# Two attention layers on eight cores: wider runs, full bias rows, column tiles and a last product in halves

## Chip, cores and metric

The kernel runs on the eight cores of one Trainium2 chip. The batch of 32 sequences is cut into four sequences a core; the cores share nothing. The metric is the time of one execution on the device, in microseconds, on the slowest core. TensorE is the engine for matrix products, VectorE, ScalarE and GpSimd are the three engines for elementwise work, and SP (SyncE) issues most of the DMAs.

## What is computed

Two conditional attention layers follow each other; each is given 32 sequences of 128 rows and 512 features, 16 heads of 32 features, and a condition of 1024 numbers a sequence. All is fp32. Cut to what matters:

```python
# layer 0, linear attention
xn = layernorm(x) * norm_scale + norm_bias
q, k, v = xn @ Wq + bq, xn @ Wk + bk, xn @ Wv + bv
k = where(mask, -inf, k);  v = where(mask, 0, v)
q = softmax(q over the 32 features of a head);  k = softmax(k over the 128 rows)
attn = einsum('bhse,bhsd->bhed', k, v);  y = einsum('bhtd,bhed->bhte', q, attn)
# layer 1, softmax attention: scores q.k over the rows, softmax, times v
# both layers end in
scale, shift = split(silu(cond) @ emb_W + emb_b)
h = layernorm(y) * norm_w + norm_b;  h = h * (1 + scale) + shift
x = x + silu(h) @ out_W + out_b
```

## The kernel before

A core's four sequences are two pairs, and a pair in one layer is a unit: units 0 and 1 are layer 0, units 2 and 3 are layer 1. Every engine has one list of instructions written out by hand, and semaphores tie the lists together; there is no planner. Most 512-wide products are done in three parts: an operand is split into an upper part that the fast fp32r format holds (`w_hi`, `xT_hi`, `u_hi`) and the rest (`w_lo`, `xT_lo`, `u_lo`), and upper times upper, upper times lower and lower times upper are added up in PSUM. So a product of 512 inner elements and 512 columns is twelve matmuls.

Weights and the condition's matrices come as 32 pieces of 512 KB (`stream`) through a ring of five places (`raw`). SP issues the load of a piece when the piece five places ahead has been used (`load`, L341); spreads and stores stand in the same queue of SP.

The parts that the change touches:

- *Bias rows of q in layer 0.* A bias is added by one more matmul: `pick_q`, which has ones in its first 33 rows, times `rows`, in which row 0 holds the upper part of the bias and row 32 the rest. `bias_row` (L856) uses 64 partitions of both. The other 64 partitions of `rows[:, 0]` hold the offsets of layer 1's masks; ScalarE (`rows_upper`, `offsets_upper`) and VectorE (`rows_parts`, `offsets`, `offset_parts`) form them later, in steps of their own.
- *v times k in layer 0* (`v_times_k`, L981). For each chunk of four heads one 128 by 128 product of v and the exponentials of k is formed in fp32. Only the four 32 by 32 blocks on its diagonal are read afterwards (`attn_blocks`, `last_attn_blocks`).
- *Spreads in layer 1.* The scores of four heads are one product whose moving operand has, for head j of four, the data of that head in partitions 32j to 32j+31 and zeros elsewhere. ScalarE clears these tiles early (`clear_wide`, L668), and for each pair four DMAs fill `k_wide` from `kT` (`spread_k`, L350) and four fill `q_wide` from `qT` (`spread_q`, L359). `rough` (L1107, L1109) forms scores that only serve to find each row's maximum, `scores` (L1127) the real ones.
- *The last output product* (`out_rows`, L1038 and L1043) forms the 512 columns of the last sequence's output, `out_add` (L1498) adds the residual in one instruction, and SP stores the 128 rows of 2 KB (`store`, L365).

On the engines' lists, TensorE's order in layer 0 is k, q, then v with the embedding's products (`embed`, L1059) laced in between, the transposes, v times k, and the next pair's k and q with the first pair's attention between them.

Of the kernel before, what the change touches and what calls it, by code (L numbers as in the profile page):

```python
# [97 lines left out]
def build():  # L98
# [14 lines left out]
    with ExitStack() as ctx:  # L113
# [56 lines left out]
        k_wide = sb("k_wide", [P, C, 2, HC, T], F32R)  # L170
# [28 lines left out]
        q_wide = sb("q_wide", [P, 2, C, 2, HC, T], F32R)  # L199
# [137 lines left out]
        def _(sp):  # L337
# [24 lines left out]
            def store(u):  # L362
                for s in range(2):
                    sp.wait_ge(out_read, 2 * u + s + 1)
                    sp.dma_start(out_dram[pair(u)][:, s], res[:, pair(u), s]).then_inc(stored, 16)  # L365
# [21 lines left out]
            store(2)  # L387
            store(3)
            sp.wait_ge(stored, 16 * SEQS)
# [122 lines left out]
        def _(act):  # L512
# [152 lines left out]
            def clear_wide(chunk):  # L665

                act.wait_ge(zero_set, 1)
                nc.scalar.activation(chunk.rearrange("p s h t -> p (s h t)"), zero[:].broadcast_to([P, 2 * HC * T]), ACT.Copy).then_inc(wide_cleared, 1)  # L668
# [7 lines left out]
            for c in range(C):  # L676
                clear_wide(k_wide[:, c])
# [11 lines left out]
            for c in range(C):  # L689
                clear_wide(q_wide[:, 1, c])  # L690
# [6 lines left out]
            clear_wide(q_wide[:, 0, C - 1])  # L697
# [15 lines left out]
            for c in range(C - 1):  # L713
                clear_wide(q_wide[:, 0, c])
# [81 lines left out]
        def _(pe):  # L796
# [23 lines left out]
            def by_rows(out, m, s, lhs_hi, lhs_lo, row=False):  # L820

                upper_rows(out, m, s, lhs_hi)
                return lower_rows(out, m, s, lhs_lo, row)
# [7 lines left out]
            def lower_rows(out, m, s, lhs_lo, row=False):  # L831

                for c in range(C):
                    last = nc.tensor.matmul(out, lhs_lo(c, s), w_hi[:, m, c, :], start=False, stop=(not row and c == C - 1))  # L834
                if row:
                    last = bias_row(out)
                return last

            def first_rows(out, m, s, lhs_hi, lhs_lo, row=False):
# [7 lines left out]
                for c in range(C):  # L847
                    last = nc.tensor.matmul(out, lhs_hi(c, s), w_lo[:, m, c, :], start=False, stop=(not row and c == C - 1))
                if row:
                    last = bias_row(out)  # L850
# [77 lines left out]
            def q0(p, s):  # L928
                if p == 1 and s == 0:
                    x_read(1)  # L930
                if p == 0 and s == 0:
                    first_rows(bank_b[:, s], QW, s, x_hi, x_lo, row=True).then_inc(q_done, 1)
                else:
                    by_rows(bank_b[:, s], QW, s, x_hi, x_lo, row=True).then_inc(q_done, 1)
# [92 lines left out]
            def out_rows(u, s):  # L1027
# [16 lines left out]
                last.then_inc(out_done, 1)  # L1044

# [43 lines left out]
            def rough(p, n):  # L1089
# [19 lines left out]
                nc.tensor.matmul(bank, qT[:, 0, c, s, :], k_wide[:, c, s].rearrange("p h t -> p (h t)"),  # L1109
# [7 lines left out]
            def scores(p, n):  # L1117
# [8 lines left out]
                for k, (ks, qs) in enumerate(((0, 0), (0, 1), (1, 0))):  # L1126
                    nc.tensor.matmul(bank, kT[:, ks, c, s, :], q_wide[:, qs, c, s].rearrange("p h t -> p (h t)"),  # L1127
# [155 lines left out]
            out_rows(3, 1)  # L1283

        @block.vector
        def _(dve):
# [213 lines left out]

            def read_embedding(n):
# [38 lines left out]
            def offsets():  # L1540
                dve.wait_ge(rows_in, 16)
# [4 lines left out]
            def rows_parts(part):  # L1546
# [3 lines left out]
                at = slice(0, P if part == 1 else P // 2)  # L1550
                nc.vector.scalar_tensor_tensor(out=rows[at, part], in0=rows_hi[at, part].bitcast(F32), scalar=row_is_lo[at], in1=rows_raw[at, part],
# [156 lines left out]
            out_add(3, 1)  # L1708
# [47 lines left out]
```

## Time and profile before

| | before |
|---|---|
| three runs | 178.85, 178.38, 177.23 us (median 178.38) |
| profiled execution | 176.94 us |
| its span on the slowest core (core 7) | 175.0 us; the other cores 173.5 to 174.6 us |
| TensorE busy | 167.6 us, 96% of the span |
| VectorE, ScalarE, GpSimd busy | 121.8, 87.6, 61.2 us |
| chain that ended last | TensorE 64%, VectorE 14%, DMA 7%, issue 7%, ScalarE 3%, GpSimd 2% |
| DMA packets | 12622, 23.39 MB; 7349 of them under 2 KB |

The span runs from the first to the last instruction on that core; the time of an execution also has what lies around it. A busy TensorE is not one at its peak, because matmuls overlap: an instruction that lasts 0.39 us from start to end can be followed by the next one after 0.23 us. The chain of waits shows the second number. Its shares sum up the whole span, so which engine sets the pace is read stretch by stretch.

### The profile page before, as it was taken

What the parts mean: (1) busy time and instruction counts of PE and PEld (TensorE: products, weight loads), DVE (VectorE), ACT (ScalarE), POOL (GpSimd) and SP (SyncE); (2) the same over time, 40 slices, a digit from 0 to 9 for tenths busy, and PEclk for the clock granted to TensorE, in tenths of its full rate; (3) what the DMA queues carried; (4) which work ended last, traced back from release to release, by engine and by line L of the source; (5) the groups of instructions that cost most, each with busy time, mean ns of one, the idle gap of its engine ahead of it and who ended that gap; (6) DMA issues with size and microseconds to landing.
All of it is one profiled execution on the core that took longest, in us unless ns stands there. A gap on an engine that the chain in (4) does not pass through costs nothing.

```text
span 175.0 us, 3969 instructions; the slowest of 8 cores (173.5 to 175.0 us)
## 1 busy us (share of the span) xinstructions
PE 167.6 (96%) x1256; PEld 135.2 (77%) x1256; DVE 121.8 (70%) x278; ACT 87.6 (50%) x140; POOL 61.2 (35%) x99
## 2 busy tenths in 40 slices
PE   5989999999999999899999999999999999999992
PEld 5989865878977887799596587777999776767781
DVE  5579999993789988798596497602262777508792
ACT  3859928375674455951551041864417004852540
POOL 6210098940589435081712220132223901001100
PEclk9999999999999999999999999999999999999999
DMA  4997996978433610716999960000004470000007
GB/s 116 220 318 236 301 286 193 338 257 234 170 120 122 181 59 0 193 51 182 290 226 304 189 137 0 4 0 4 4 20 100 86 155 4 0 6 2 0 0 240
DMA packets 12622, 23.39 MB, mean 134 GB/s; under 512 B 1205, under 2 KB 7349, under 8 KB 12602
## 3 DMA queue, kind: packets, MB, share of 16 engines
q1 hardware_dynamic: 12024, 22.04, 44.3%
q10 hardware_dynamic: 578, 1.10, 2.4%
q8 instruction: 10, 0.16, 0.5%
q14 instruction: 10, 0.08, 0.1%
HBM read 18.94 MB, written 1.05 MB: 114 GB/s over the span
## 4 chain that ended last, share of the span: by engine, by line
PE 64%; DVE 14%; issue 7%; DMA 7%; ACT 3%; POOL 2%; SPq 2%; DVEq 1%; ACTq 0%; POOLq 0%
PE bank_a L871 7%; PE bank_b L871 5%; PE bank_a L1127 4%; PE bank_b L1127 4%; DMA q_wide<-qT 4%; PE bank_t L1059 3%; PE bank_b L829 3%; DMA res<-x 3%; PE bank_a L829 2%; PE bank_y L1038 2%; DVE yz L1451 2%; PE bank_a L892 2%; PE bank_t L892 2%; PE bank_b L834 2%; DVE y_stats L1455 2%
## 5 line engine op out<-in xcount | busy, mean ns | idle before, releaser
L437 POOL TENSOR_TENSOR w_lo<-raw,w_hi 128x512 fp32r<-128x512 f32 x18 | 24.2, 1371 | 36.3 <-ACT w_hi L520 22.1
L520 ACT CAST w_hi<-raw 128x1024 fp32r<-128x1024 f32 x15 | 15.3, 1047 | 3.2 <-PE bank_a L883 2.3
L871 PE MATMUL bank_a<-xT_hi,w_hi 128*128 128x256 f32 x48 | 12.5, 293 | 0.2 <-issue 0.2
L639 ACT ACTIVATE prob<-bank_a,score_off 128x512 f32<-128x512 f32 x8 | 5.4, 688 | 13.6 <-PE bank_a L1131 13.6
L871 PE MATMUL bank_a<-xT_hi,w_lo 128*128 128x256 f32 x48 | 12.0, 282 | 0.0
L800 PE MATMUL bank_a<-ident 128*128 128x128 f32 x56 | 9.6, 350 | 1.9 <-POOL ident L453 1.9
L408 POOL TENSOR_TENSOR y_rstd<-y_moments,eps 128x1 f32<-128x1 f32 x8 | 1.5, 189 | 27.8 <-DVE y_moments L1460 27.8
L443 POOL TENSOR_TENSOR v<-v,cols_sb 128x512 f32<-128x512 f32 x4 | 4.2, 1041 | 19.9 <-DVE v L1390 19.9
L800 PEld LDWEIGHTS bank_a<-ident 128*128 128x128 f32 x56 | 9.2, 262 | 1.9 <-issue 1.9
L1474 DVE TENSOR_SCALAR yz<-bank_y,film 128x128 f32<-128x128 f32 x26 | 8.8, 403 | 2.6 <-PE bank_y L1005 2.5
L423 POOL TENSOR_TENSOR res<-res,wide_rows 128x512 f32<-128x512 f32 x8 | 10.5, 1342 | 0.0
L1447 DVE RECIPROCAL y_sum<-bank_y 128x16 f32<-128x16 f32 (+1 forms) x5 | 1.2, 232 | 13.3 <-PE bank_y L1168 13.3
L871 PEld LDWEIGHTS bank_a<-xT_hi,w_hi 128*128 128x128 f32 x48 | 9.1, 190 | 1.4 <-issue 1.4
L1336 DVE TENSOR_TENSOR w_lo<-raw,w_hi 128x1024 fp32r<-128x1024 f32 x7 | 9.6, 1408 | 0.0
L871 PEld LDWEIGHTS bank_a<-xT_hi,w_lo 128*128 128x128 f32 x48 | 9.1, 190 | 0.0
L1059 PE MATMUL bank_t<-raw,cond_pad 128*32 128x512 f32 x64 | 8.3, 603 | 0.0
L829 PE MATMUL bank_a<-w_hi,xT_hi 128*128 128x512 f32 x20 | 8.1, 406 | 0.0
L871 PE MATMUL bank_b<-xT_hi,w_hi 128*128 128x256 f32 x32 | 8.1, 285 | 0.0
L871 PE MATMUL bank_b<-xT_hi,w_lo 128*128 128x256 f32 x32 | 8.0, 283 | 0.0
L1127 PE MATMUL bank_a<-q_wide,kT 128*128 128x512 f32 x24 | 7.6, 424 | 0.4 <-DMA q_wide<-qT 0.4
L668 ACT ACTIVATE q_wide<-zero 128x1024 fp32r<-128x1024 f32 x8 | 7.9, 1048 | 0.0
L541 ACT ACTIVATE yz<-yz,y_shift,y_rstd 128x512 f32<-128x512 f32 x6 | 4.9, 813 | 6.0 <-POOL y_shift L415 6.0
(258 smaller groups left out, 481.9 us busy)
## 6 DMA issues: line engine op xcount, KB each, us to landing
raw<-stream SPq DMA_DIRECT2D x32, 512.0 KB, 6.8
q_wide<-qT SPq DMA_DIRECT2D x8, 256.0 KB, 5.9
wide_rows<-wide ACTq DMA_DIRECT2D x2, 512.0 KB, 5.7
k_wide<-kT SPq DMA_DIRECT2D x8, 128.0 KB, 3.8
out<-res SPq DMA_DIRECT2D x4, 256.0 KB, 2.6
res<-x SPq DMA_DIRECT2D x2, 256.0 KB, 4.2
res<-x SPq DMA_DIRECT2D x1, 512.0 KB, 10.5
cols_sb<-cols ACTq DMA_DIRECT2D x1, 46.0 KB, 3.1
```

The costliest lines, as they stand in the source:

```text
L423: nc.gpsimd.tensor_tensor(out=res[:, pair(u), s], in0=res[:, pair(u), s], in1=wide[:, 1], op=ALU.add).then_inc(res_biased, 1)
L437: nc.gpsimd.tensor_tensor(out=w_lo[:, m, 2 * h + j], in0=raw[:, slot_of(i), j * D:(j + 1) * D], in1=w_hi[:, m, 2 * h + j].bitcast(F32), op ...
L520: nc.scalar.copy(w_hi[:, m, 2 * h:2 * h + 2].rearrange("p c d -> p (c d)"), raw[:, slot_of(i)]).then_inc(w_upper, 1)
L668: nc.scalar.activation(chunk.rearrange("p s h t -> p (s h t)"), zero[:].broadcast_to([P, 2 * HC * T]), ACT.Copy).then_inc(wide_cleared, 1)
L800: nc.tensor.matmul(bank_a[:, 1, 0:P], ident[:], ident[:], start=True, stop=True)
L829: nc.tensor.matmul(out, lhs_hi(c, s), w[:, m, c, :], start=(c == 0 and w is w_hi), stop=False)
L871: return nc.tensor.matmul(out, w[:, m, c, f * P:(f + 1) * P], x[:, c].rearrange("p s t -> p (s t)"), start=start, stop=stop)
L892: nc.tensor.matmul(outs[f], w[:, KW, c, f * P:(f + 1) * P], x[:, c].rearrange("p s t -> p (s t)"), start=start, stop=False)
L1059: last = nc.tensor.matmul(bank_t[tile * DH:(tile + 1) * DH, 0], cond_pad[:, k + j, :], raw[:, slot_of(pieces[j]), h * D:(h + 1) * D], star ...
L1127: nc.tensor.matmul(bank, kT[:, ks, c, s, :], q_wide[:, qs, c, s].rearrange("p h t -> p (h t)"), start=(k == 0), stop=False)
L1336: nc.vector.tensor_tensor(out=w_lo[:, m, 2 * h:2 * h + 2].rearrange("p c d -> p (c d)"), in0=raw[:, slot_of(i)], in1=w_hi[:, m, 2 * h:2 * ...
L1474: last = nc.vector.tensor_scalar(z[:, s, c], z_bank(u, s, c), film[:, layer(u), 0, c, n:n + 1], film[:, layer(u), 1, c, n:n + 1], ALU.mult ...
```

## The change

- The wide tiles are laid out by head first, `[P, HC, C, 2, T]` for k and `[P, HC, 2, C, 2, T]` for q. A spread DMA now writes, in each partition, one run of 4 KB (k) or 8 KB (q) where it wrote runs of 512 bytes. The matmuls read the four heads of a chunk from four places. ScalarE clears by head, with as many instructions of the same size as before.
- The bias product of q uses all 128 partitions of `pick_q` and `rows`. Accordingly the first combination of `rows[:, 0]` covers all 128 partitions, the offsets are formed after it, and the second pair's bias product waits until the offsets are done.
- v times k is formed head by head: four products of 32 by 32 for each chunk, each into its own 32 partitions of PSUM, which puts it on one of four column tiles of TensorE.
- The last output product is formed in two halves of 256 columns, in two banks. VectorE adds each half by itself and SP stores each by itself.

```diff
-        k_wide = sb("k_wide", [P, C, 2, HC, T], F32R)
+        k_wide = sb("k_wide", [P, HC, C, 2, T], F32R)
-        q_wide = sb("q_wide", [P, 2, C, 2, HC, T], F32R)
+        q_wide = sb("q_wide", [P, HC, 2, C, 2, T], F32R)
...
-                    sp.dma_start(k_wide[part, :, :, j, :].bitcast(F32).rearrange("p c s t -> p (c s) t"),
-                                 kT[part, 0].bitcast(F32).rearrange("p c s t -> p (c s) t")).then_inc(k_spread_in, 16)
+                    sp.dma_start(k_wide[part, j].bitcast(F32).rearrange("p c s t -> p (c s t)"),
+                                 kT[part, 0].bitcast(F32).rearrange("p c s t -> p (c s t)")).then_inc(k_spread_in, 16)
...
-                    sp.dma_start(q_wide[part, :, :, :, j, :].bitcast(F32).rearrange("p a c s t -> p (a c s) t"),
-                                 qT[part].bitcast(F32).rearrange("p a c s t -> p (a c s) t")).then_inc(q_spread_in, 16)
+                    sp.dma_start(q_wide[part, j].bitcast(F32).rearrange("p a c s t -> p (a c s t)"),
+                                 qT[part].bitcast(F32).rearrange("p a c s t -> p (a c s t)")).then_inc(q_spread_in, 16)
...
+            def store_half(h):
+                sp.wait_ge(out_read, 2 * UNITS + h)
+                at = slice(h * D // 2, (h + 1) * D // 2)
+                sp.dma_start(out_dram[PAIRS - 1][:, 1, at], res[:, PAIRS - 1, 1, at]).then_inc(stored, 16)
...
-                at = slice(0, P if part == 1 else P // 2)
-                nc.scalar.copy(rows_hi[at, part], rows_raw[at, part]).then_inc(rows_step, 1)
+                nc.scalar.copy(rows_hi[:, part], rows_raw[:, part]).then_inc(rows_step, 1)
...
-            def bias_row(out):
+            def bias_row(out, p):
                 pe.wait_ge(picks_cleared, 4)
-                pe.wait_ge(rows_done, 2)
-                return nc.tensor.matmul(out, pick_q[0:P // 2], rows[0:P // 2, 0, :], start=False, stop=True)
+                pe.wait_ge(rows_done, 2 if p == 0 else 3)
+                return nc.tensor.matmul(out, pick_q[:], rows[:, 0, :], start=False, stop=True)
...
                 for c in range(C):
-                    last = nc.tensor.matmul(bank_y[:, s, c * P:(c + 1) * P], v0[:, s, c * P:(c + 1) * P],
-                                            kx[:, s, c * P:(c + 1) * P], start=True, stop=True)
+                    for h in range(HC):
+                        at = slice(c * P + h * DH, c * P + (h + 1) * DH)
+                        last = nc.tensor.matmul(bank_y[h * DH:(h + 1) * DH, s, at], v0[:, s, at], kx[:, s, at], start=True, stop=True)
                 last.then_inc(kv_done, 1)
...
+            def last_out_rows():
+                u, s = UNITS - 1, 1
+                for h, out in enumerate((bank_b[:, 1, 0:D // 2], bank_y[:, 0, 0:D // 2])):
+                    at = slice(h * D // 2, (h + 1) * D // 2)
+                    for c in range(C):
+                        if h == 0 and c % 2 == 0:
+                            pe.wait_ge(uhi_done, tail_count(u, s, c // 2))
+                        for w in (w_hi, w_lo):
+                            nc.tensor.matmul(out, u_hi[:, s, c, :], w[:, OW, c, at], start=(c == 0 and w is w_hi), stop=False)
+                    for c in range(C):
+                        if h == 0 and c % 2 == 0:
+                            pe.wait_ge(ulo_done, tail_count(u, s, c // 2))
+                        last = nc.tensor.matmul(out, u_lo[:, s, c, :], w_hi[:, OW, c, at], start=False, stop=(c == C - 1))
+                    last.then_inc(out_done, 1)
...
-                nc.tensor.matmul(bank, qT[:, 0, c, s, :], k_wide[:, c, s].rearrange("p h t -> p (h t)"),
+                nc.tensor.matmul(bank, qT[:, 0, c, s, :], k_wide[:, :, c, s, :],
...
-                    nc.tensor.matmul(bank, kT[:, ks, c, s, :], q_wide[:, qs, c, s].rearrange("p h t -> p (h t)"),
+                    nc.tensor.matmul(bank, kT[:, ks, c, s, :], q_wide[:, :, qs, c, s, :],
...
             def offsets():
-                dve.wait_ge(rows_in, 16)
+                dve.wait_ge(rows_step, 2)
+                dve.wait_ge(rows_done, 2)
...
-                at = slice(0, P if part == 1 else P // 2)
-                nc.vector.scalar_tensor_tensor(out=rows[at, part], in0=rows_hi[at, part].bitcast(F32), scalar=row_is_lo[at], in1=rows_raw[at, part],
+                nc.vector.scalar_tensor_tensor(out=rows[:, part], in0=rows_hi[:, part].bitcast(F32), scalar=row_is_lo[:], in1=rows_raw[:, part],
```

## Rows read from the trace of the kernel before

**Rows 1.** Busy us (instructions) by stretch and engine, then TensorE clock, DMA share, GB/s.

```profile
19.00:44.00 25.00, 25.00 (x156) 18.04 (x156) 20.58 (x47) 15.19 (x22) 14.76 (x16) 1.00 0.86 263
44.00:57.00 13.00, 13.00 (x80) 10.88 (x79) 11.12 (x30) 8.23 (x11) 10.50 (x13) 1.00 0.40 135
57.00:87.00 30.00, 28.91 (x197) 24.39 (x196) 25.14 (x51) 16.39 (x29) 12.79 (x20) 1.00 0.48 136
```

**Rows 2.** The second q spread: chain (start, us, what) and timeline.

```profile
138.83 6.17 DMA q_wide<-qT
...
143.84 1.04 PE L1005 MATMUL bank_y<-ident,yz 128*128 128x128 f32 x8
145.23 0.93 PE L1127 MATMUL bank_a<-q_wide,kT 128*128 128x512 f32 x3 [0.35 <-DMA q_wide<-qT]
```

**Rows 3.** The chain in order of time: start us, us on the chain, what.

```profile
22.10 0.43 PE bank_b L856
22.53 2.01 PE bank_b L829 x8
24.54 0.91 PE bank_b L834 x4
...
37.53 1.79 PE bank_y L981 x16
...
48.97 1.84 PE bank_b L829 x8
...
103.17 0.23 PE bank_b L1107
...
113.36 0.44 PE bank_y L1159 x16
```

**Rows 4.** Timeline of VectorE: the two combinations of the bias rows.

```profile
15.83 0.75 DVE L1551 SCALAR_TENSOR_TENSOR bias_rows<-rows_hi,row_is_lo,rows_raw 128x512 fp32r<-128x512 f32 x1
...
18.77 0.74 DVE L1551 SCALAR_TENSOR_TENSOR bias_rows<-rows_hi,row_is_lo,rows_raw 64x512 fp32r<-64x512 f32 x1
```

**Rows 5.** Two embedding products; two stream loads, each with its time to landing.

```profile
35.44 1.06 PE L1059 MATMUL bank_t<-raw,cond_pad 128*32 128x512 f32 x8
...
39.25 1.06 PE L1059 MATMUL bank_t<-raw,cond_pad 128*32 128x512 f32 x8
...
L341 SPq DMA_DIRECT2D raw<-stream x1: 387/387/387, 27.0 to 27.0; - x1
...
DMA to landing us min/median/max: 7.9/7.9/7.9
...
L341 SPq DMA_DIRECT2D raw<-stream x1: 327/327/327, 30.9 to 30.9; - x1
...
DMA to landing us min/median/max: 7.0/7.0/7.0
```

**Rows 6.** Timeline at a round of four column tiles; durations by line, ns min/median/max.

```profile
39.25 0.64 PE L1059 MATMUL bank_t<-raw,cond_pad 128*32 128x512 f32 x4
...
L1059 PE MATMUL bank_t<-raw,cond_pad x64: 592/592/617, 25.8 to 100.1; 128*32 128x512 f32 x64
L1059 PEld LDWEIGHTS bank_t<-raw,cond_pad x64: 106/108/110, 25.8 to 99.7; 128*32 128x32 f32 x64
...
L981 PEld LDWEIGHTS bank_y<-kx,v x32: 186/192/192, 37.3 to 72.5; 128*128 128x128 f32 x32
```

**Rows 7.** Timeline of VectorE shortly before 57 us.

```profile
52.84 1.46 DVE L1474 TENSOR_SCALAR yz<-bank_y,film 128x128 f32<-128x128 f32 x4 [0.19 <-PE bank_y L1005]
```

**Rows 8.** Chain, VectorE's timeline, and the last store's time to landing.

```profile
42.06 1.44 PE bank_a L871 x12
...
171.92 0.69 DVE res L1498
...
162.02 0.42 DVE L1451 TENSOR_TENSOR yz<-bank_t,y_sum 128x256 f32<-128x256 f32 x1
...
DMA to landing us min/median/max: 2.0/2.0/2.0
```

More of the change, by code:

```diff
@@ L358, in spread_q, with store @@
                     part = slice(DH * j, DH * j + DH)
[L359 to L365 removed]
+                    sp.dma_start(q_wide[part, j].bitcast(F32).rearrange("p a c s t -> p (a c s t)"),
+                                 qT[part].bitcast(F32).rearrange("p a c s t -> p (a c s t)")).then_inc(q_spread_in, 16)
+            def store(u, s):
+                sp.wait_ge(out_read, 2 * u + s + 1)
+                sp.dma_start(out_dram[pair(u)][:, s], res[:, pair(u), s]).then_inc(stored, 16)
+            def store_half(h):
+                sp.wait_ge(out_read, 2 * UNITS + h)
+                at = slice(h * D // 2, (h + 1) * D // 2)
+                sp.dma_start(out_dram[PAIRS - 1][:, 1, at], res[:, PAIRS - 1, 1, at]).then_inc(stored, 16)
             sp.dma_start(res[:, 0, 0], x_dram[0][:, 0]).then_inc(x_in[0], 16)
@@ L386, in _ @@
             spread_q(1)
-            store(2)
-            store(3)
-            sp.wait_ge(stored, 16 * SEQS)
+            store(2, 0)
+            store(2, 1)
+            store(3, 0)
+            store_half(0)
+            store_half(1)
+            sp.wait_ge(stored, 16 * (SEQS + 1))
         @block.gpsimd
@@ L675, in _ @@
             nc.scalar.activation(warm_act[:], eps[:, 0:1], ACT.Tanh)
-            for c in range(C):
-                clear_wide(k_wide[:, c])
+            for h in range(HC):
+                clear_wide(k_wide[:, h])
             act.wait_ge(cols_in, 16)
@@ L688, in _ @@
             nc.scalar.activation(cond_t[:], cols[:, COND:NCOLS], ACT.Tanh, scale=0.5).then_inc(cond_tanh_done, 1)
-            for c in range(C):
-                clear_wide(q_wide[:, 1, c])
+            for h in range(HC // 2, HC):
+                clear_wide(q_wide[:, h, 0])
+                clear_wide(q_wide[:, h, 1])
             upper(0, VW, 0)
@@ L696, in _ @@
             offsets_upper()
-            clear_wide(q_wide[:, 0, C - 1])
+            clear_wide(q_wide[:, 1, 1])
             x_norm(1, 0)
@@ L712, in _ @@
             act.wait_ge(counted, 1)
-            for c in range(C - 1):
-                clear_wide(q_wide[:, 0, c])
+            clear_wide(q_wide[:, 0, 0])
+            clear_wide(q_wide[:, 0, 1])
+            clear_wide(q_wide[:, 1, 0])
             upper(1, KW, 0)
@@ L818, in x_read, with by_rows @@
                 pe.wait_ge(x_scaled_v, 2 * u + 2)
-            def by_rows(out, m, s, lhs_hi, lhs_lo, row=False):
+            def by_rows(out, m, s, lhs_hi, lhs_lo, row=None):
                 upper_rows(out, m, s, lhs_hi)
@@ L829, in upper_rows, with lower_rows, first_rows @@
                         nc.tensor.matmul(out, lhs_hi(c, s), w[:, m, c, :], start=(c == 0 and w is w_hi), stop=False)
-            def lower_rows(out, m, s, lhs_lo, row=False):
+            def lower_rows(out, m, s, lhs_lo, row=None):
                 for c in range(C):
-                    last = nc.tensor.matmul(out, lhs_lo(c, s), w_hi[:, m, c, :], start=False, stop=(not row and c == C - 1))
-                if row:
-                    last = bias_row(out)
+                    last = nc.tensor.matmul(out, lhs_lo(c, s), w_hi[:, m, c, :], start=False, stop=(row is None and c == C - 1))
+                if row is not None:
+                    last = bias_row(out, row)
                 return last
-            def first_rows(out, m, s, lhs_hi, lhs_lo, row=False):
+            def first_rows(out, m, s, lhs_hi, lhs_lo, row=None):
                 pe.wait_ge(w_upper, UPPERS.index(PLACE["w", 0, m, 1]) + 1)
@@ L847, in first_rows @@
                 for c in range(C):
-                    last = nc.tensor.matmul(out, lhs_hi(c, s), w_lo[:, m, c, :], start=False, stop=(not row and c == C - 1))
-                if row:
-                    last = bias_row(out)
+                    last = nc.tensor.matmul(out, lhs_hi(c, s), w_lo[:, m, c, :], start=False, stop=(row is None and c == C - 1))
+                if row is not None:
+                    last = bias_row(out, row)
                 return last
-            def bias_row(out):
+            def bias_row(out, p):
                 pe.wait_ge(picks_cleared, 4)
-                pe.wait_ge(rows_done, 2)
-                return nc.tensor.matmul(out, pick_q[0:P // 2], rows[0:P // 2, 0, :], start=False, stop=True)
+                pe.wait_ge(rows_done, 2 if p == 0 else 3)
+                return nc.tensor.matmul(out, pick_q[:], rows[:, 0, :], start=False, stop=True)
             def x_hi(c, s):
@@ L1499, in out_add, with last_out_add @@
                                         op=ALU.add).then_inc(out_read, 1)
+            def last_out_add():
+                dve.wait_ge(res_biased, 2 * UNITS)
+                for h, out in enumerate((bank_b[:, 1, 0:D // 2], bank_y[:, 0, 0:D // 2])):
+                    at = slice(h * D // 2, (h + 1) * D // 2)
+                    dve.wait_ge(out_done, 2 * UNITS + h)
+                    nc.vector.tensor_tensor(out=res[:, PAIRS - 1, 1, at], in0=out, in1=res[:, PAIRS - 1, 1, at],
+                                            op=ALU.add).then_inc(out_read, 1)
             def read_embedding(n):
@@ L1707, in _ @@
             out_add(3, 0)
-            out_add(3, 1)
+            last_out_add()
     return nc
```

11 lines of the change are left out of this document (6 added, 5 removed).

## Prediction

> **What bounds the kernel now.** I read four views in this order: busy time by stretch, the chain of waits, the timelines of the engines around each edit, and the landing times of DMAs. By stretch, TensorE has no gap from 19 to 57 us, while VectorE is busy for 20.58 of the first 25 us and 11.12 of the next 13; from 57 to 87 us TensorE has gaps [rows 1]. The chain says the same: it runs on TensorE through the first two of these stretches, on VectorE, GpSimd and ScalarE (statistics, root, normalising) through the third, then on TensorE again, with a break at a DMA [rows 2], and closes with a mixed tail of twelve products, an add and a store. So an edit on TensorE counts in full before 44 us, where VectorE has caught up and waits, in part up to 57 us, and hardly from 57 to 87 us.
>
> **Bias rows.** Each of the four bias products that use 64 rows of the array takes 0.43 us in the chain, and the eight 512-wide products behind the first take 2.01 us [rows 3]. A 512-wide product of 128 rows takes 0.91/4 = 0.23 us, and eight undisturbed ones 1.84 us [rows 3]. With all 128 rows I price a bias product at 0.23 us and take the disturbance behind it as gone. First bias row: 0.20 + 0.17 = 0.37 us. Second: 0.20 us, since the column-tiled embedding product behind it breaks the stream in either version. Sum 0.57 us, on the path. The price is ScalarE's copy and VectorE's combination of the first bias part over 128 instead of 64 partitions: the combination takes 0.75 us on 128 and 0.74 us on 64 partitions [rows 4], so nothing; I give the copy, which also works along 512 elements of each partition, nothing too. The new waits of offsets() are on steps that VectorE has passed already in its own order, and the second pair's wait for the third bias step is one that VectorE meets while TensorE is still in the first pair's products. Were it late, TensorE would stand with the whole second q product behind it.
>
> The gain meets a limit at once. The third embedding product starts at 35.44 us, and the last piece of the stream that it needs was issued at 27.0 us and took 7.9 us, so it landed at 34.9 [rows 5]. From a landing to TensorE's start 0.23 us pass (q_wide lands at 138.83 + 6.17 = 145.00, its product starts at 145.23 [rows 2]). So TensorE can be early there by 35.44 - 34.9 - 0.23 = 0.3 us only. That load waits for GpSimd and for the loads ahead of it in SP's queue, not for TensorE, so I don't move it.
>
> **v times k.** The first pair's products take 1.79 us as 16 instructions (two passes of each fp32 product) [rows 3]. They become 64 of 32 columns by 32 columns, in 16 rounds of four column tiles. No row shows this shape. Lower end: a round of four 128-wide tiles takes 0.44/4 = 0.11 us [rows 3]; a quarter of the columns would give 0.028, so 0.44 us in all. Upper end: the round stays at 0.11 us, 1.76 us. I take the middle way that the weight loads suggest: a load of 32 columns takes 108 ns, one of 128 columns 192 [rows 6], so 84 ns for 96 columns, 28 ns for 32; a load and a product one after the other give 0.056 us a round, 0.9 us in all. Gain 0.9 us. The switch into column tiles is paid now ahead of the embedding product behind it and moves forward; it doesn't double. What is late next is again the stream: the fourth embedding product starts at 39.25 us, its last piece was issued at 30.9 and took 7.0, so it landed at 37.9 [rows 5]; more than 39.25 - 37.9 - 0.23 = 1.1 us cannot be used. 0.3 + 0.9 = 1.2 is cut to **1.1 us**. VectorE's copies of the blocks, the next k products and the transposed embedding follow TensorE or have slack.
>
> What the rows show is that four products on different column tiles start together: four of them end 0.64 us after the first one's start, when the longest takes 0.617 [rows 6]. The Trainium skill, "TensorE: Matmul & The Clock Gate", section "Wait — 56ns, not 53.3ns?", says that start to start never drops below about 25 ns however small the product is. By that rule, as an estimate, 64 products would take 1.6 us, and the sum below would be 1.13 instead of 1.74 us; the row speaks against it for different tiles. The mechanism is my first rival.
>
> The second pair's v times k lies in the stretch from 57 to 87 us, where the chain is on the other engines; it gains two switches of the array. Its ends are 1.3 us less and some 0.4 us more (two times the 0.20 us of a bias row's switch); I take 0, since TensorE has 1.1 us of gaps in that stretch [rows 1]. Without that cover the 0.4 us would be paid.
>
> **Bias rows three and four** save TensorE 0.20 us each and something behind them, shortly before 57 us, but VectorE follows nearly without a pause there: it waits for TensorE for 0.19 us at 52.84 [rows 7]. Between 0 and 0.19 us; I take **0.1**.
>
> **Spreads.** The same bytes go in runs of 4 and 8 KB instead of 512 bytes, in the same eight transfers a pair. The k spreads and the first q spread are waited for by nobody, so they bring nothing; SP issues them in the same order, and the stream loads behind them can only be earlier. The second q spread ends a wait: TensorE is done with the transposes at 143.84 + 1.04 = 144.88 and starts the scores at 145.23, released by that DMA [rows 2]. If the landing comes forward by 0.4 us or more, 0 to 0.35 us are won; I take **0.3**, and behind it the scores are bound by TensorE itself. The products now read four runs of 512 bytes that lie 4 or 8 KB apart. The nearest row is a product whose moving operand has four separate runs too (one row repeated for four heads): 0.23 us in the chain, like any 512-wide one [rows 3]. I take 0; my third rival prices the other end. The clearing writes the same addresses in the same order.
>
> **The last product.** Two times twelve 256-wide products, 1.44 us each [rows 8], against 1.84 + 0.91 = 2.75 us [rows 3]: 0.13 us more. The add behind it shrinks from 0.69 us to a 256-wide one, 0.42 [rows 8]: 0.27 us less. The first half's add and store run beside the second half's products; VectorE has finished the other adds by then. The last store lands 2.0 us after its issue [rows 8]; with half the bytes, and ahead of it in SP's queue a transfer issued about a microsecond before, it takes between the same (2.0) and, with nothing fixed in it, half (1.0). No row splits a landing into a fixed and a moving part, so I stay near the row itself: 0.1 us less. Tail: -0.27 + 0.13 - 0.1 = **-0.24 us**.
>
> **Sum.** 1.1 + 0.1 + 0.3 + 0.24 = 1.74 us. The profiled execution took 176.94 us, with a span of 175.0 and 1.9 us around it; it would take 175.2. It stands 1.4 us under the median of the runs shown, 178.38. The steps are the same there: 178.38 - 1.74 = 176.6 us, 1.0% less.
>
> **Rivals.**
> 1. *Column tiles bound by their issue.* If the 0.44/16 = 0.0275 us between instructions of the 128-wide tiles [rows 3] is the rate at which TensorE takes them, v times k keeps 64 x 0.0275 = 1.76 us. Against it: the four starts [rows 6]; for it: a longer run at a faster pace is in no row. Then 0.3 us remain before 44 us, and 178.4 - 0.3 - 0.1 - 0.3 - 0.24 = 177.4 us. Chance 0.22.
> 2. *The early gain is swallowed.* The stream lands later on the slowest core (a slack of 0.3 us is little), or VectorE, 20.58 of 25 us busy, sets the pace up to 44 us. Then the spread and the tail remain: 177.8 us. Chance 0.14.
> 3. *Slower: split reads.* 16 rough and 48 score products read runs that lie far apart. If TensorE paid for each jump, the price falls on every one of the 64, most of them on the path after 87 us. It decides from 1.74/64 = 0.027 us each; at 0.06 us it is 3.8 - 1.7 = 2.1 us, 180.5. Against it is the row with four runs [rows 3], though its runs are one and the same. Chance 0.06.
> 4. *More than I count.* The stream pieces land earlier once TensorE frees them earlier, or the slowest core is one with more slack: 0.57 + 1.35 us before 44 us, 0.19, 0.35 and half a microsecond in the tail, some 2.9 us: 175.5 us. Chance 0.14.
> 5. *The runs stay short.* If the transfers are cut into small packets as before, only the 0.3 us are missing: 176.9. Chance 0.04.
>
> **How the numbers follow.** My forecast has 0.40: 176.6 us, its own range 176.0 to 177.3. Three runs before lie 1.6 us apart, so 1% (1.8 us) is about what a measurement here can tell from no change. The forecast stands at that border: half of it counts as faster. Faster by over 1%: 0.20 + 0.14 + 0.08 from a median that falls low in rivals 1, 2 and 5 = 0.42. Slower by over 1%: rival 3 above 0.06 us, and a little for a high median, 0.06. Within 1%: 0.52. The range reaches from below rival 4's 175.5, with the tail's outer bound, to just under no change, and leaves out rival 3: 175.0 to 178.2.
>
> **What would show it.** Bias products of about 0.23 us with the array at 128 rows, and 1.84 us for the eight behind the first; the first v times k in 0.4 to 1.2 us (1.6 or more is rival 1); the third and fourth embedding products right behind their pieces' landing; the transposed embedding read by VectorE about 1.1 us earlier; no wait of the second scores for q_wide, and its landing a microsecond or more before them; scores and rough products still at 0.23 us (more is rival 3); a last add of 0.42 us. The forecast is wrong if the piece at 34.9 or 37.9 moves by half a microsecond, if the stretch from 57 to 87 us grows by what came early, or if the store's landing changes by more than 0.5 us.

## The result and the profile after

The changed kernel took 176.2 us (median of 6 runs, 175.58 to 179.12), the kernel before 178.72 us beside it (6 runs, 177.23 to 180.69). The ratio is 0.9896, with a 95% interval of 0.9867 to 0.9925: 1.04% or 1.86 us less. The ratio leaves out the executions more than 1.5% above the fastest of their kernel, so it isn't the quotient of the two medians. I had forecast 176.6 us, 1.74 us less, in a range of 175.0 to 178.2. Several of its steps were off, in both directions, so the total agrees better than its parts, and that is luck.

In the profiled execution core 0 was held up and took it to 179.12 us, so I read the other cores. The spans of the cores (the view of all cores; us, then the mean granted clock of TensorE):

```profile
core 0: 177.3 us, clock 0.990
core 1: 173.9 us, clock 1.000
...
core 3: 172.3 us, clock 0.999
...
core 5: 171.5 us, clock 0.997
...
core 7: 174.1 us, clock 0.990
```

Before, the cores' spans lay between 173.5 and 175.0 us. Now core 5 is undisturbed, core 1 waits for the stream, and core 7 both waits for the stream and loses clock. These three kinds of core explain the result. First core 5, by the chain of waits (start, us on the chain, what), against [rows 3, 8]:

```profile
20.94 1.82 PE bank_b L838 x8
...
35.58 0.76 PE bank_y L992 x61
...
165.41 0.95 PE bank_b L1065 x8
166.82 0.96 PE bank_y L1065 x8
```

The eight products behind the first bias row take 1.82 us instead of 2.01. The first v times k takes 0.76 us instead of 1.79. The last output product is two halves of 0.95 and 0.96 us, each with four more products behind it. By line, v times k on core 5 (columns: instructions, ns min/median/max, first and last start):

```profile
L992 PEld LDWEIGHTS bank_y<-kx,v x64: 106/113/113, 35.5 to 36.1; 128*32 128x32 f32 x64
L992 PE MATMUL bank_y<-kx,v x64: 189/196/217, 35.5 to 36.1; 128*32 128x32 f32 x64
```

Each of the 64 instructions (32 products in two passes) lasts some 196 ns, but all of them start within some 0.6 us, 10 ns apart on average: the four column tiles overlap.

The timeline of TensorE on core 5 (start, us, line, idle time before): the two first bias products and the embedding product behind them, and then the start of the second pair's scores behind the transposes.

```profile
20.55 0.39 PE L865 MATMUL bank_b<-bias_rows,pick_q 128*128 128x512 f32 x1
...
23.52 0.39 PE L865 MATMUL bank_b<-bias_rows,pick_q 128*128 128x512 f32 x1
23.83 1.07 PE L1085 MATMUL bank_t<-raw,cond_pad 128*32 128x512 f32 x8
...
140.79 1.03 PE L1015 MATMUL bank_y<-ident,yz 128*128 128x128 f32 x8
141.58 0.94 PE L1153 MATMUL bank_a<-q_wide,kT 128*128 128x512 f32 x3
```

The second bias product is followed after 0.31 us. The scores have no wait in front of them any more [rows 2]; they start 0.24 us before the transposes' (modelled) end. The q spread in the stretch before them (line L359, four transfers), VectorE's last add, and the page's count of packets:

```profile
DMA to landing us min/median/max: 3.0/4.3/5.8
```

```profile
168.34 0.42 DVE L1533 TENSOR_TENSOR res<-bank_y,res 128x256 f32<-128x256 f32 x1 [0.65 <-PE bank_y L1069]
```

```profile
DMA packets 7135, 23.40 MB, mean 132 GB/s; under 512 B 1221, under 2 KB 1477, under 8 KB 6858
```

The last add is 0.42 us as priced [rows 8], and 7349 short packets have become 1477.

**Where time is lost again.** On core 1 (timeline of TensorE) the second embedding product and, in layer 1, the second one again wait for a piece of the stream:

```profile
29.50 1.07 PE L1085 MATMUL bank_t<-raw,cond_pad 128*32 128x512 f32 x8 [1.43 <-DMA raw<-stream]
...
85.17 1.07 PE L1085 MATMUL bank_t<-raw,cond_pad 128*32 128x512 f32 x8 [0.84 <-DMA raw<-stream]
```

Core 7 waits for a piece at its first embedding product. Core 0, the slowest, waits at the second one of layer 1, the longest wait of all; behind it its clock falls too (0.50 of full speed between 88 and 90 us), and the product takes 1.94 us instead of 1.07:

```profile
26.27 1.06 PE L1085 MATMUL bank_t<-raw,cond_pad 128*32 128x512 f32 x8 [1.77 <-DMA raw<-stream]
```

```profile
86.95 1.94 PE L1085 MATMUL bank_t<-raw,cond_pad 128*32 128x512 f32 x8 [2.82 <-DMA raw<-stream]
```

On core 7 the second pair's v times k is followed by a wait for ScalarE, and then the products of k in layer 1 run at half the pace. First the timeline of TensorE, then busy time by stretch (us and instructions of TensorE, its weight loads, VectorE, ScalarE, GpSimd; then granted clock, DMA share, GB/s):

```profile
72.49 0.37 PE L880 MATMUL bank_a<-xT_hi,w_hi 128*128 128x256 f32 x1 [1.11 <-ACT xT_hi L556]
...
73.30 0.41 PE L880 MATMUL bank_a<-xT_hi,w_hi 128*128 128x256 f32 x1
73.52 0.41 PE L880 MATMUL bank_a<-xT_hi,w_lo 128*128 128x256 f32 x1
...
76.22 0.28 PE L880 MATMUL bank_a<-xT_hi,w_hi 128*128 128x256 f32 x1
76.34 0.28 PE L880 MATMUL bank_a<-xT_hi,w_lo 128*128 128x256 f32 x1
```

```profile
70.00:72.00 2.00, 1.17 (x67) 0.76 (x65) 1.42 (x3) 1.91 (x5) 0.00 (x0) 1.00 0.78 231
72.00:74.00 2.00, 1.51 (x8) 1.54 (x9) 1.64 (x4) 1.96 (x6) 0.15 (x1) 0.68 1.07 217
74.00:76.00 2.00, 2.00 (x11) 2.00 (x11) 1.94 (x4) 1.22 (x2) 2.00 (x2) 0.50 0.22 76
```

One 256-wide product follows another after 0.22 us at 73.5 and after 0.12 us at 76.3: the clock was granted at its lower level, 1.2 instead of 2.4 GHz, from about 72.7 to 76 us.

### The profile page after: what moved, and what is told of

Its sections match the earlier page's. It is cut to its first block, busy times and chain, and to the rows that moved or that the text cites. A ratio compares the mean times of both kernels' runs of the same rounds, so it can differ in the third digit from the quotient of the medians.

```text
span 177.3 us, 4190 instructions; the slowest of 8 cores (171.5 to 177.3 us)
## 1 busy us (share of the span) xinstructions
PE 165.0 (93%) x1364; PEld 133.2 (75%) x1364; DVE 122.3 (69%) x279; ACT 87.5 (49%) x140; POOL 61.5 (35%) x99
## 3 DMA queue, kind: packets, MB, share of 16 engines
HBM read 18.94 MB, written 1.05 MB: 113 GB/s over the span
## 4 chain that ended last, share of the span: by engine, by line
PE 63%; DMA 12%; DVE 11%; issue 6%; POOL 3%; ACT 2%; DVEq 0%; ACTq 0%; SPq 0%; POOLq 0%
DMA raw<-stream 10%; PE bank_a L880 7%; PE bank_b L880 5%; PE bank_t L1085 4%; PE bank_b L1153 4%; PE bank_a L1153 4%; DMA res<-x 3%; PE bank_y L1048 2%; PE bank_a L838 2%; PE bank_b L838 2%; PE bank_t L838 2%; PE bank_y L1015 2%; DVE yz L1500 2%; PE bank_t L901 2%; PE bank_a L901 2%
## 5 line engine op out<-in xcount | busy, mean ns | idle before, releaser
L445 POOL TENSOR_TENSOR w_lo<-raw,w_hi 128x512 fp32r<-128x512 f32 x18 | 24.2, 1371 | 35.4 <-ACT w_hi L528 22.1
L1085 PE MATMUL bank_t<-raw,cond_pad 128*32 128x512 f32 x64 | 9.4, 660 | 3.7 <-DMA raw<-stream 3.7
L809 PE MATMUL bank_a<-ident 128*128 128x128 f32 x56 | 8.2, 314 | 1.9 <-POOL ident L461 1.9
L809 PEld LDWEIGHTS bank_a<-ident 128*128 128x128 f32 x56 | 7.9, 228 | 1.9 <-issue 1.9
L615 ACT ACTIVATE z_tanh<-yz 128x512 f32<-128x512 f32 (+1 forms) x10 | 5.1, 539 | 7.5 <-DVE yz L1500 7.5
L880 PE MATMUL bank_a<-xT_lo,w_hi 128*128 128x256 f32 x48 | 7.8, 284 | 0.1
```

The costliest lines, as they stand in the source:

```text
L445: nc.gpsimd.tensor_tensor(out=w_lo[:, m, 2 * h + j], in0=raw[:, slot_of(i), j * D:(j + 1) * D], in1=w_hi[:, m, 2 * h + j].bitcast(F32), op ...
L809: nc.tensor.matmul(bank_a[:, 1, 0:P], ident[:], ident[:], start=True, stop=True)
L880: return nc.tensor.matmul(out, w[:, m, c, f * P:(f + 1) * P], x[:, c].rearrange("p s t -> p (s t)"), start=start, stop=stop)
L1085: last = nc.tensor.matmul(bank_t[tile * DH:(tile + 1) * DH, 0], cond_pad[:, k + j, :], raw[:, slot_of(pieces[j]), h * D:(h + 1) * D], star ...
```

## Experiments

Whole times carry 0.3% of uncertainty, more than most parts are worth. So I cut the trace of every kernel into five stretches and read them on cores that no late piece and no fall of the clock touches; there they repeat within about 0.05 us from core to core (C of the two layouts with short runs: 0.3). **A**: first bias product to VectorE's reading of the first transposed embedding. **B**: to the second pair's first film step on VectorE ("the second modulated state" in the expectations, which count it from the first pair's, 8.9 us after the embedding is read). **C**: to the second pair's first score. **D**: to the end of the last output product. **E**: to the last store's issue. What lies ahead of A is in no stretch: the first bias product starts 20.4 to 22.0 us into the span before and 20.5 to 22.1 us after, differently on each core, and that scatter is as large as the gain.

| kernel | A | B | C | D | E | ratio to before, 95% |
|---|---|---|---|---|---|---|
| before | 22.13 | 42.45 | 58.4 | 26.55 | 0.87 | 1 |
| changed | 20.60 | 42.44 | 58.0 | 26.64 | 0.60 | 0.9896 (0.9867 to 0.9925) |
| changed, once more | 20.59 | 42.46 | 58.0 | 26.64 | 0.60 | 0.9904 (0.9870 to 0.9937) |
| v times k whole | 21.65 | 42.46 | 58.0 | 26.64 | 0.60 | 0.9983 (0.9957 to 1.0009) |
| bias rows of 64 | 21.07 | 42.44 | 58.0 | 26.64 | 0.60 | 0.9911 (0.9879 to 0.9944) |
| short runs | 20.60 | 42.46 | 58.55 | 26.63 | 0.60 | 0.9947 (0.9927 to 0.9968) |
| last product whole | 20.59 | 42.47 | 58.0 | 26.55 | 0.87 | 0.9936 (0.9898 to 0.9973) |
| tiles in the first pair only | 20.58 | 42.46 | 58.0 | 26.64 | 0.60 | 0.9927 (0.9893 to 0.9961) |
| tiles in the second pair only | 21.65 | 42.45 | 58.0 | 26.63 | 0.61 | 0.9898 (0.9866 to 0.9930) |
| embedding product moved | 20.59 | 41.62 | 60.06 | 26.63 | 0.60 | 0.9936 (0.9914 to 0.9959) |

**One part undone at a time.** My theory is the prediction's: each part pays where it lies on the path, and the stream limits the early two.

*v times k whole* (both pairs):

```diff
-                    for h in range(HC):
-                        at = slice(c * P + h * DH, c * P + (h + 1) * DH)
-                        last = nc.tensor.matmul(bank_y[h * DH:(h + 1) * DH, s, at], v0[:, s, at], kx[:, s, at], start=True, stop=True)
+                    last = nc.tensor.matmul(bank_y[:, s, c * P:(c + 1) * P], v0[:, s, c * P:(c + 1) * P], kx[:, s, c * P:(c + 1) * P], ...)
```

> The changed kernel with v times k as one 128x128 product a chunk again. Theory (the column tiles bring the larger part of the early gain): the first pair takes 1.8 to 2.0 us again where the changed kernel shows 0.8, and the second 2.0 where it shows 1.0; from the first bias product to the combination of the first embedding the cores with no late stream piece take 21.6 to 21.9 us where the changed kernel shows 20.6 to 20.9 and the kernel before 22.1; the whole is 0.7 to 1.1 us slower than the changed kernel, 0.995 of the kernel before. Rival 1 (the tiles' gain is swallowed by stream pieces that land late): the early stretch stays within 0.3 us of the changed kernel's and the whole within 0.3 us, 0.990 to 0.991 of the kernel before. Rival 2 (both gains are capped together by the pieces): the stretch is 0.5 us longer, the whole 0.3 to 0.6.

A is 1.05 us longer and nothing else moves, as the theory says; the rival by which late pieces swallow the gain fails on undisturbed cores. The second pair takes 2.0 us again at no cost on these cores: TensorE then waits 0.17 us behind it instead of 1.1.

*Bias rows of 64* (`pick_q[0:P // 2]`, `rows[0:P // 2, 0, :]`, with the copies and combinations over 64 partitions):

> The changed kernel with the bias product and its rows over 64 partitions again. Theory: from the first bias product to the second 3.35 us again where the changed kernel shows 2.97, and 0.1 more up to the first embedding product; the early stretch is 0.4 to 0.6 us longer on the cores whose stream pieces are in time and 0 to 0.3 on those that wait for one; the whole 0.3 to 0.5 us slower than the changed kernel, 0.992 to 0.993 of the kernel before. Rival (the gain only ends in a wait for a stream piece): the step returns between the products, but the combination of the embedding comes as early as in the changed kernel, and the whole is the same within 0.15 us.

3.35 us between the first two bias products, A 0.47 us longer: the step is real. Two of this run's cores wait for a piece (A of 22.4), where part of it would be lost. The whole time doesn't resolve it (0.9911).

*Short runs* (the old layout of both wide tiles):

> The changed kernel with k_wide and q_wide laid out as before, spread in runs of 512 bytes. Theory: the second q spread lands 1.3 to 1.8 us later after its issue, the second scores wait for it again by 0.2 to 0.4 us, the pace of rough and scores products stays within 1%; the whole 0.2 to 0.4 us slower than the changed kernel, 0.991 to 0.992 of the kernel before. Rival 1 (the scores wait for the transposes ahead of them in either layout): the same within 0.1 us. Rival 2 (moving operands read in four pieces are slower): the pace of the rough and scores products falls by over 2% in this run and the whole is faster by up to 1 us.

C is 0.55 us longer, more than expected. The timeline of TensorE shows the wait back:

```profile
142.50 0.93 PE L1151 MATMUL bank_a<-q_wide,kT 128*128 128x512 f32 x3 [0.44 <-DMA q_wide<-qT]
```

D, which holds all scores of the second pair, is the same within 0.02 us in both layouts: reading four runs far apart costs nothing, which refutes the slower rival.

*Last product whole*:

> The changed kernel with the last output product whole, added and stored in one piece. Theory: from the end of the last product to the last store's issue 0.87 us again where the changed kernel shows 0.60, from the first of the last scores to the last product's end 0.1 less, the last store's landing 2.06 for 1.97; the whole 0.2 to 0.3 us slower than the changed kernel, 0.991 of the kernel before. Rival (the split product and the second store eat what the shorter add gives): the same within 0.1 us or faster.

E is 0.27 us longer and D 0.09 shorter: the tail is worth 0.18 us. A gain in the last store's landing isn't shown: the median over the cores is 2.06 us whole and 1.97 in the changed kernel, but 2.19 in the changed kernel once more.

The four undone parts add up to 1.05 + 0.47 + 0.55 + 0.18 = 2.25 us; the changed kernel's five stretches are together 2.1 us shorter than those of the kernel before. No part hides another on an undisturbed core.

**The clock.** *The changed kernel once more*, as the measure beside the next three:

> The changed kernel once more, with nothing changed, as the measure for the three kernels beside it. Theory: 0.987 to 0.993 of the kernel before; about one core execution in five to seven shows a mean granted clock of 0.99 or less, from a stretch at half clock behind the second pair of v times k.

0.9904, and 18 of 80 core executions at a mean clock of 0.99, somewhat more than expected. Over the executions compared here the median core's span fell from 174.35 to 172.60 us, by 1.75, and the slowest core's from 175.3 to 174.0, by 1.3: the cores lie further apart than before.

*Column tiles in the first pair only* (`if p == 0:` before the loop over heads, the 128x128 product otherwise):

> The changed kernel with v times k in column tiles for the first pair only; the second pair is one 128x128 product a chunk again. Theory (the shorter second pair gains nothing, and leaves TensorE so much idle time that on some cores the granted clock falls to half behind it for about 3 us, which costs 1.2 us there): the early stretch stays at 20.6 us on cores with no late stream piece, the second pair takes 2.0 us again, no core shows a mean clock of 0.99 or less from that stretch, cores without a late piece need 33.6 us from the first to the second modulated state as the undisturbed ones of the changed kernel do, and the slowest core is 0.3 to 0.8 us faster than in the changed kernel. Rival 1 (the fall of the clock comes from the earlier arrival, not from the second pair): clocks of 0.99 as often as in the changed kernel, the time the same. Rival 2 (the second pair was worth its microsecond): 0.5 to 1 us slower.

*Column tiles in the second pair only* (`if p == 1:`):

> The changed kernel with v times k in column tiles for the second pair only. Theory: the early stretch is 21.64 us on cores without a late piece as in the kernel with both pairs whole, the second pair takes 1.04 us but gives nothing from the first to the second modulated state (33.6 us where the clock holds), and about one core execution in five shows a mean clock of 0.99 or less; the whole 0.9 to 1.6 us slower than the changed kernel, 0.997 to 1.001 of the kernel before, no faster than with both pairs whole (0.998). Rival 1 (the second pair does gain): 33.6 us is undercut and the whole is 0.5 us or more below the kernel with both pairs whole. Rival 2 (the falls of the clock come with the earlier arrival of the whole chain): falls are as rare as in the kernel with both pairs whole.

What ties the fall of the clock to the second pair is a count. In the traces of the eight kernels whose second pair is in column tiles, the granted clock between 68 and 78 us is down (0.83 on the mean) on 19 of 64 cores. In the six whose second pair is whole (the kernel before, v times k whole, first pair only, and three below) it is on none of 48. In all executions compared a core's mean clock is 0.99 or lower in 127 of 496 cases with tiles in the second pair and in 10 of 992 without; so a few falls have another origin, and 4 of them are among the 88 with tiles in the first pair only, where I expected none. With tiles in the second pair only it falls on 3 of 8 although A is long, so the earlier arrival isn't what does it. Ahead of a fall TensorE had the short products and then 1.1 us of waiting for ScalarE; with whole products it is occupied for 2.0 us and waits for 0.17. A core that falls needs 0.73 us more in B and C together (core 7 of the changed kernel: 92.29 us from the first film step to the score, against 91.56 on core 5). B alone is 1.2 us longer there; 0.43 us come back in C, which on an undisturbed core has that much slack (58.0, and 57.57 on cores that arrive late).

But the gain that I expected from avoiding it is missing: 0.9927 against 0.9904, intervals overlapping. In the run with tiles in the first pair only the slowest core (175.7 us) is one whose A is 23.8 us, held up by the stream and not by the clock. In the changed kernel once more the slowest core is one at 0.99 in 5 of 10 executions, so a small price of the falls can't be excluded; these runs don't resolve it. Tiles in the second pair only came out at 0.9898, no slower than the changed kernel, where I expected 0.997 to 1.001 and both whole give 0.9983. No stretch of an undisturbed core shows why: A to E are those of both whole. The median core does show the microsecond of the first pair (173.45 us, against 172.6 in the changed kernel once more and 173.7 with both whole), but the slowest core doesn't (174.4, against 174.0 and 175.3). Some 0.3% of the difference to both whole lies in the kernel before, which took 177.99 us on average beside this run and 177.44 beside the other; the rest stays open. So what the first pair's tiles alone are worth to the slowest core isn't shown, and I take no gain of the second pair from it. Which cores are late differs from execution to execution, and the slowest one counts.

**The waits for the stream.** *The second embedding product of layer 1 moved back*, behind the transposes and a half of the q product:

```diff
             embed(1, 0)
-            embed(1, 2)
             turn_y(1, 0)
             turn_y(1, 1)
             q1(0, 1)
+            embed(1, 2)
```

> The changed kernel with the second embedding product of layer 1 moved behind the transposes of the second pair's normalized rows and the second half of the query product, so that its wait for a stream piece holds nothing of the chain up. Theory: the cores that wait for that piece (34.2 to 35.9 us from the first to the second modulated state, and more) come back to 33.6 to 33.8 unless their clock falls; the slowest core is 0.3 to 0.6 us faster. Rival 1 (the piece's slot is freed later, and the next pieces come later by as much): the wait turns up at the last embedding products or at the first rough products, the time is the same. Rival 2 (too few of the slowest cores wait there): the same within 0.2 us.

This failed, in a way that I hadn't thought of. On undisturbed cores B is 0.83 us shorter and C 2.06 us longer, 1.2 us lost. TensorE's timeline on an undisturbed core, in the changed kernel once more and then here:

```profile
80.96 1.92 PE L1085 MATMUL bank_t<-raw,cond_pad 128*32 128x512 f32 x16
82.81 0.66 PE L1015 MATMUL bank_y<-ident,yz 128*128 128x128 f32 x4
83.71 0.63 PE L1015 MATMUL bank_y<-ident,yz 128*128 128x128 f32 x4 [0.24 <-ACT yz L549]
```

```profile
80.94 1.07 PE L1085 MATMUL bank_t<-raw,cond_pad 128*32 128x512 f32 x8
81.94 0.66 PE L1015 MATMUL bank_y<-ident,yz 128*128 128x128 f32 x4
83.70 0.63 PE L1015 MATMUL bank_y<-ident,yz 128*128 128x128 f32 x4 [1.11 <-ACT yz L549]
```

The second set of transposes starts at 83.70 in both, set by ScalarE's normalising. The embedding product had filled that wait; moved, it stands on the path behind it.

*Both edits together*:

> The two edits together: v times k in column tiles for the first pair only, and the second embedding product of layer 1 moved behind the transposes. Theory: neither the fall of the clock nor the wait for the piece is left, all cores whose early stream pieces come in time need 33.6 to 33.8 us from the first to the second modulated state; 0.6 to 1.2 us faster than the changed kernel, 0.983 to 0.987 of the kernel before. Rival (late pieces of the early stretch alone set the slowest core): the same as the changed kernel within 0.3 us.

0.9979 (0.9946 to 1.0011): no fall of the clock in the trace, but the moved product's price (B 41.60, C 60.08 on undisturbed cores).

*Half of each embedding piece left out*, in the changed kernel, in the kernel before, and in the changed kernel with tiles in the first pair only:

```diff
-                sp.dma_start(raw[:, slot_of(i)], stream[i])
+                n = 2 * D if PIECES[i][0] == "w" else D
+                sp.dma_start(raw[:, slot_of(i), 0:n], stream[i][:, 0:n])
```

> The changed kernel with half of each embedding piece of the stream left out: only its first 512 columns are loaded, the products read old data in the rest, so that the 16 embedding pieces move half their bytes. Theory (what the changed kernel gains early is cut on some cores by pieces that land late, and that sets the slowest core): from the first bias product to the combination of the embedding 20.6 us on all cores, no wait for a piece at the embedding products of either layer; the median core as in the changed kernel without late pieces, the slowest core 0.5 to 1.0 us faster than in the changed kernel, 0.985 of the kernel before; what is left of the spread is the x tile's landing and the fall of the clock. Rival (the spread of the cores comes from the x tile and the clock alone): the slowest core the same within 0.2 us.

> The kernel before with the same half of each embedding piece left out. Theory: its embedding products start late enough for the pieces, so the early stretch stays 22.1 us on all cores and the time changes by less than 0.3 us, 0.998 to 1.0 of the kernel before. Rival (pieces set the slowest core of this kernel as well): 0.5 us or more faster, so that nothing of the difference between the two halved kernels is the stream's.

> The halved changed kernel with the second pair of v times k as one 128x128 product a chunk again. Theory (the fall of the granted clock behind the shorter second pair costs its core 1.2 us, and with the stream out of the way it sets the slowest core in most executions): no core at a mean clock of 0.99 or less from that stretch, the slowest core 0.3 to 0.8 us faster than the halved changed kernel's, 0.980 to 0.983 of the kernel before. Rival (the falls seldom meet the slowest core): the same as the halved changed kernel within 0.2 us.

The changed kernel came to 0.9807 (0.9760 to 0.9854) of the whole kernel before, with A between 20.58 and 20.64 us on all eight cores; with whole pieces A runs from 20.60 to 22.88. The kernel before came to 0.9948 (0.9921 to 0.9975), more than I expected: it waits for pieces too (in its profiled execution 0.30 us on core 0 at the second embedding product, 0.56 us on core 5 in layer 1). The change alone is then 0.9807/0.9948 = 0.986, 1.4% or 2.5 us, against 1.0% with whole pieces, and the slowest core's span falls by 2.1 us (175.0 to 172.9) instead of 1.3. That the waits vanish with the halved pieces is shown (on none of the 24 cores of these three does an embedding product wait for one); that late pieces take some 0.6 us of the gain from the slowest core is what these numbers point to, but the intervals are too wide to show it. The third kernel gave 0.9845 (0.9789 to 0.9901), not faster than the first: the slowest core shows no price of the falls here either.

No variant that does the whole work beats the changed kernel clear of the intervals.

## Why the prediction was right, and where not

- **Bias rows one and two, 0.57 us:** measured 0.47. From the first product to the second the step shrank from 3.35 to 2.97 us, 0.38 against 0.37 priced. The second was worth 0.1, not 0.20: what follows it, an embedding product in column tiles, starts 0.31 us later in place of 0.43 [rows 3], not 0.23. The change from the whole array to column tiles costs something in either version.
- **v times k, 0.9 us:** the mechanism held; it takes 0.76 us on the chain where I took 0.9, between bounds as far apart as 0.44 and 1.76, and brings 1.05 us. Rival 1 is refuted: the instructions start 10 ns apart on average. By the Trainium skill, "TensorE: Matmul & The Clock Gate", section "Wait — 56ns, not 53.3ns?", instructions would be at least some 25 ns apart; across column tiles the 10 ns decide against it. The same page of the Trainium skill, section "Why this matters for your kernels", has products with outputs at 32 partitions of their own run at the same time, and that is what the trace shows.
- **The limit by the stream, 1.1 us:** mis-sized as a single number. Taken from one core's landings, it was meant for all. On core 5 the pieces land early enough and A gains the full 22.13 - 20.60 = 1.53 us; on others A gains 0.8 (core 4) or loses 0.75 (core 1). Nor was it always the third or fourth product: on core 7 the first waited (1.77 us), on core 1 the second (1.43), on core 4 the third (0.65), on core 0 the fourth (0.87). The trace before shows this slack on every core, and I read it on core 7 alone: from its last piece's landing to its start the second product has between 0.14 us (core 0, where it waited already) and 1.65 us (core 6), the third between 0.51 (core 7) and 3.30, the fourth between 0.89 and 2.77. From landing to start 0.13 us pass (29.37 to 29.50), not 0.23. The prediction's own sign against it shows as well: on core 7 the two pieces land at 34.11 and 37.25 us instead of 34.9 and 37.9, though all of its A starts 0.9 us earlier. Rivals 2 and 4 each describe some of the cores.
- **Bias rows three and four, 0.1 us:** 0. VectorE comes to the film step of the first pair's second sequence 0.18 us sooner after the embedding, and B is the same: what follows it waits for other engines.
- **The stretch from 57 to 87 us passes the gain on:** so on undisturbed cores (B 42.45 and 42.44). On others this is the step that failed: it gives back 0.7 us by the clock, or by a piece that lands late in layer 1: 0.65 us on core 1 (B and C together 101.08 us, against 100.43 on core 5) and 4.2 us on core 0 (104.65). I had named only a growth of the stretch as a sign, with no mechanism. The second v times k cost and gained nothing in time, as taken, but it brought the fall of the clock.
- **The second q spread, 0.3 us with 0.35 at most:** 0.45 to 0.55, outside my bounds. I counted from the transposes' modelled end, but a product starts 0.24 us before the end of the one ahead. So the idle time in front of these products was less than what removing their wait gave.
- **The tail, 0.24 us:** 0.18. The add gave its 0.27, the halved product cost 0.09 against 0.13, and the 0.1 us of the store's landing doesn't stand out of the scatter between runs.
- **Split reads, 0; short packets gone:** as taken; rivals 3 and 5 are refuted.

On an undisturbed core the sum is 1.53 + 0.45 + 0.18 = 2.16 us. The slowest core got 1.86. My 1.74 was too small by 0.4 us in the gains and left out about 0.3 us of losses; the stream is the likely cause of most of these. That the two misses nearly cancel is luck.

## What to carry over

Read the limit behind a gain on all cores, not on the one that the page shows: a kernel that is timed by its slowest core earns the full gain of an edit only on cores whose transfers leave room for it. Before shortening or moving work on an engine that waits anyway, look at what the work covers: here the second v times k stood in front of a wait, and the embedding product inside one. When a wait is removed, count from where the engine could have started, not from the end of what ran ahead.

## What was unexpected of the hardware

- 64 fp32 matmul instructions with outputs of 32 by 32 on four column tiles started within 0.6 us, though each lasted 196 ns.
- Replacing 2.0 us of products by 1.0 us in front of a wait, which then grew from 0.17 to 1.1 us, made TensorE's granted clock fall from 2.4 to 1.2 GHz for 3.4 us on 19 of 64 cores, and on none of 48 without it. Why on these cores and not on the others stays open.
- The same transfer, issued at nearly the same time after each core's start, took between 3.9 and 6.3 us on different cores of one execution (the piece for the second embedding product was issued at 23.5 us on core 5 and landed at 27.42; on core 7 it was issued at 23.4 and landed at 29.73, on core 1 at 23.9 and 29.37).
